# Three GpSimd dispatches in place of one, in the last two attention bodies of a hybrid block kernel

## Chip, cores, metric

One core of one Trainium2 chip runs the whole kernel. The metric is the device time of one execution in microseconds (us). Lower is better.

## What is computed

The input is x with 16 images of 128 channels and 16 x 16 pixels, float32. The reference, cut to what matters:

```python
x = x + conv4x4(group_norm(x))                 # one 4x4 filter for every channel
t = to_tokens(x)                               # 16 images, 256 tokens each, 128 channels
t = t + attention(layer_norm(t))               # 8 heads of 16, softmax over the 256 tokens
u = layer_norm(t)
logits = u @ router_w.T + router_b             # 8 experts
val, idx = top_k(logits, 2); weights = softmax(val)
for each token and each of its two experts e:
    h1, h2 = split(u @ fc1_w[e].T + fc1_b[e]);  y = (silu(h1) * h2) @ fc2_w[e].T + fc2_b[e]
t = t + sum of weights * y
```

## The kernel before

The program has three stages. Lead-in and attention run as numbered bodies, i = -5 to 17; a body works at several images at once. Body i does the softmax of image i, and for image n = i - 2 it adds the projected attention to the tokens (VectorE, L1425), takes mean and variance of every token (L1368, L1371, tile `mv`), normalises (L1391, tile `ln`) and has TensorE transpose the result (`second_norm`, L1821) and multiply it with the router's weights (`router`, L1828). Between variance and normalising stands GpSimd: it adds epsilon (L817, `ve`) and raises to the power -1/2 (L819, `rs`). VectorE's L1391 waits for that on the semaphore `ln2_rstd`. The images 14 and 15 are normalised in the bodies 16 and 17, which have no softmax of their own any more.

The images are routed in five batches of 3, 3, 3, 3 and 4. When a batch's slots are known, its token tiles (128 tokens) are sent to `rows_d` in DRAM, grouped by expert: one indirect DMA of GpSimd for each tile and each of its two choices, called a dispatch (L759). A batch of 3 images has 12. Before the second choices of a part of the batch are sent, an instruction on GpSimd (L756) adds 1 to a column of the tile, which must wait until the first choices of that part have landed (`dispatched`). The fourth batch (images 9 to 11) gets its slots in body 15.

Where dispatches stand in GpSimd's instruction stream is written out when the program is built. Every body from 5 on has three places, and `STORE_BATCHES` says how many dispatches of the waiting list each place takes: the first triple for bodies up to 15, the second for bodies 16 and 17 (`BUSY_TILL` = 16):

```python
return STORE_BATCHES[int(i >= BUSY_TILL)][place]
```

In bodies 16 and 17 all three places come behind `ve` and `rs` of that body. What is left when the bodies end is sent there, ahead of the first result:

```python
run_bodies(pool, body, between)
for b, j in dispatches_left:
    dispatch(b, j)
```

The expert stage follows: 71 tiles of 128 rows, in steps. For tile s SyncE loads rows from `rows_d`; TensorE transposes them (L1883), multiplies with the first weights (fc1, L1892), VectorE adds the bias (L1504, "hidden" below), ScalarE does silu (L1092), VectorE the gate (L1522), TensorE transposes the gate (L1887) and multiplies with the second weights (fc2, L1912), VectorE adds the second bias (L1516), and GpSimd scatters the result to DRAM (L863). Results lie in a ring of eight slots. The steps are interleaved: step s does fc1 of tile s and fc2 of tile s - 3. Image 15's `second_norm` stands in TensorE's and ScalarE's step 1, its `router` in step 2. The last batch (images 12 to 15) is routed during steps 3 to 9 and its 16 dispatches alternate with scatters from step 10 on. The loads of the tiles 0 to 28 need only the first three batches; the fourth batch's dispatches must have landed before tile 29 is loaded.

VectorE runs its instructions in the order of the program, too: it reaches the first hidden tile only after image 15's L1391.

Of the kernel before, what the change touches and what calls it, by code (L numbers as in the profile page):

```python
# [104 lines left out]
REFILL = 4  # L105
TABLE_FOUND, TABLE_TURNED = 17, 19
TURNED_IN = (13, 16)
STORE_BATCHES = ((1, 2, 1), (1, 1, 1))
BUSY_TILL = IMAGES


# [33 lines left out]
def build(nc, x, conv_kernel, w_qkv, w_out, b_out, router_w, router_b, fc1_w, fc1_b, fc2_w, fc2_b,  # L145
          c_first, c_route, out):
    ctx = ExitStack()
    with ctx:
# [504 lines left out]
        def _(pool):  # L653
# [108 lines left out]
            def at_once(i, place):  # L762

                return STORE_BATCHES[int(i >= BUSY_TILL)][place]

# [1204 lines left out]
```

## Time and profile before

| what | us |
|---|---|
| median of 3 runs (lowest to highest) | 402.66 (397.35 to 403.37) |
| the profiled execution, its own time | 401.25 |
| its span, first to last instruction | 399.3 |

The profiled execution has 1.95 us outside its span. Mean granted TensorE clock over the span is 0.952 of full speed. Times in the rows are counted from the span's start. "Idle before <-X" is how long the engine stood still ahead of the instruction and what it was released by; "issue" means that it waited for nothing that the profile shows.

### The profile page before, as it was taken

The numbers are of one execution on the slowest core, as the hardware profiler recorded it, in microseconds if no ns is written. First come the engines' busy times: TensorE is split into PE (matmuls) and PEld (weight loads), VectorE is DVE, ScalarE is ACT, GpSimd is POOL, SyncE is SP. The second block draws the span as 40 slices with busy tenths as digits, with TensorE's granted clock in tenths as the row PEclk, the third lists the DMA queues.
The fourth block names the chain that finished last, engine by engine and source line by source line (L and its number), as shares of the span: only waits on it lengthen the run. The fifth ranks groups of instructions, "written<-read, shape, count | busy, mean of one in ns | idle before, by whom it ended". The sixth has DMA issues, their size and how long they took to land.

```text
span 399.3 us, 8898 instructions
## 1 busy us (share of the span) xinstructions
PE 335.0 (84%) x2563; PEld 235.0 (59%) x2564; DVE 294.9 (74%) x823; ACT 222.8 (56%) x581; POOL 207.4 (52%) x310
## 2 busy tenths in 40 slices
PE   0788688999999898997779779889898799999642
PEld 0677455777677666765556554556575467776521
DVE  4863757888888787878777575768876588889882
ACT  1365436677766676666656645445454455555541
POOL 4361210321144647854744878637777777665610
PEclk9999959999999999999999997989999999999955
DMA  7955576555567677677651023312344233329561
GB/s 242 264 167 171 173 210 170 174 168 159 151 185 205 177 201 208 165 214 186 184 178 37 26 63 79 81 54 78 83 129 98 68 108 90 93 76 272 200 213 59
DMA packets 57081, 58.48 MB, mean 146 GB/s; under 512 B 7256, under 2 KB 48736, under 8 KB 57040
## 3 DMA queue, kind: packets, MB, share of 16 engines
q1 hardware_dynamic: 52720, 49.09, 43.8%
q0 software_dynamic: 4320, 8.89, 6.8%
q8 instruction: 20, 0.33, 0.3%
q14 instruction: 21, 0.17, 0.1%
HBM read 35.50 MB, written 22.45 MB: 145 GB/s over the span
## 4 chain that ended last, share of the span: by engine, by line
PE 34%; DMA 23%; SPq 16%; DVE 12%; issue 6%; ACT 4%; POOL 3%; DVEq 0%; POOLq 0%
DMA parts_d<-qk_parts 15%; SPq L547 12%; PE score_pair L1892 10%; PE bank L1912 5%; DMA qk_rows<-parts_d 3%; PE bank L1659 3%; PE bank L1887 2%; DVE x_all L1504 2%; POOL rows_d L759 2%; PE score_pair L1614 2%; PE bank L1717 2%; SPq L553 1%; SPq L555 1%; PE max_pair L1633 1%; DVE tok L1482 1%
## 5 line engine op out<-in xcount | busy, mean ns | idle before, releaser
L1348 DVE TENSOR_REDUCE neg_max<-max_pair 128x4 f32<-128x1024 f32 x64 | 78.3, 1224 | 36.9 <-PE max_pair L1633 36.8
L863 POOL DMA_INDIRECT results_d<-qk_parts,y_index x71 | 69.7, 982 | 35.1 <-ACT y_index L900 16.3
L945 ACT ACTIVATE probs<-score_pair 128x1024 f32<-128x1024 f32 x64 | 65.5, 1023 | 25.3 <-PE score_pair L1619 24.8
L1892 PE MATMUL score_pair<-w,x_all 128*128 x142 | 75.5, 614 | 0.3 <-ACT x_all L900 0.3
L759 POOL DMA_INDIRECT rows_d<-ln_all,slot x64 | 66.2, 1035 | 16.7 <-issue 12.5
L1912 PEld LDWEIGHTS bank<-w,x_all 128*128 128x128 f32 x284 | 42.7, 193 | 34.1 <-issue 33.6
L1092 ACT ACTIVATE x_all<-x_all 128x256 f32<-128x256 f32 x71 | 29.5, 415 | 52.6 <-DVE x_all L1504 51.7
L1504 DVE TENSOR_TENSOR x_all<-score_pair,b 128x512 f32<-128x512 f32 x71 | 49.0, 690 | 4.8 <-PE score_pair L1892 1.9
L1522 DVE TENSOR_TENSOR x_all<-x_all 128x256 f32<-128x256 f32 x71 | 30.3, 427 | 21.4 <-ACT x_all L1092 20.7
L1912 PE MATMUL bank<-w,x_all 128*128 x284 | 44.0, 278 | 0.7 <-ACT logits L900 0.6
L1633 PE MATMUL max_pair<-qk_rows 64*128 64x256 f32 x256 | 29.0, 305 | 13.5 <-DVE neg_max L1348 6.8
L1619 PE MATMUL score_pair<-qk_rows 64*128 64x256 f32 x256 | 38.5, 379 | 0.0
L1659 PE MATMUL bank<-probs,v_aug 128*32 128x256 f32 x512 | 35.1, 393 | 1.9 <-ACT shift L900 1.7
L1887 PE MATMUL bank<-first_consts,x_all 128*128 128x128 f32 x142 | 28.1, 280 | 5.6 <-DVE x_all L1522 5.4
L1633 PEld LDWEIGHTS max_pair<-qk_rows 64*128 64x128 f32 x256 | 19.8, 189 | 17.8 <-DVE neg_max L1348 8.9
L1614 PE MATMUL score_pair<-shift,pick 64*128 64x512 bf16 x128 | 25.4, 394 | 3.1 <-ACT probs L945 2.8
L803 POOL TENSOR_SCALAR ve<-mv 128x2 f32<-128x2 f32 x16 | 3.7, 234 | 45.6 <-DVE mv L1371 45.5
L900 ACT ACTIVATE x_all<-bank 128x256 f32<-128x256 f32 x71 | 26.7, 376 | 0.1
L1619 PEld LDWEIGHTS score_pair<-qk_rows 64*128 64x128 f32 x256 | 25.5, 196 | 1.8
L1391 DVE TENSOR_SCALAR ln<-tok,mv,rs 128x128 f32<-128x128 f32 x64 | 20.0, 365 | 4.5 <-POOL rs L805 2.2
L1516 DVE TENSOR_TENSOR qk_parts<-bank,b 128x128 f32<-128x128 f32 x71 | 20.2, 284 | 4.2 <-PE bank L1912 2.6
L1712 PE MATMUL bank<-xnT,band 128*128 128x128 f32 x128 | 21.2, 290 | 2.1 <-DVE band L1181 1.8
(183 smaller groups left out, 646.7 us busy)
## 6 DMA issues: line engine op xcount, KB each, us to landing
qk_rows<-parts_d SPq DMA_DIRECT2D x128, 128.0 KB
parts_d<-qk_parts SPq DMA_DIRECT2D x32, 256.0 KB
x_all<-rows_d SPq DMA_DIRECT2D x71, 64.5 KB, 1.9
qk_rows<-results_d SPq DMA_DIRECT2D x16, 256.0 KB, 4.6
x_all<-in_x_dram SPq DMA_DIRECT2D x4, 512.0 KB, 6.9
parts_d<-qk_parts SPq DMA_DIRECT2D x16, 128.0 KB
b<-in_L_ffn_fc_b_dram SPq DMA_DIRECT2D x8, 256.0 KB, 5.1
out_dram<-ln_all SPq DMA_DIRECT2D x16, 128.0 KB
```

Source lines behind the costliest of these rows:

```text
L547: sp.dma_start(rows, src[q, a * DIM_HEAD:(a + PARTS) * DIM_HEAD, odd:HEADS:2, :]).then_inc(qk_in, 16)
L759: pool.indirect_dma_start(rows_d, bass.IndirectOffsetOnAxis(ap=slot[:, k, tile:tile + 1], axis=0), ln2_all[:, n, h, :], None).then_inc(dis ...
L863: pool.indirect_dma_start(results_d, bass.IndirectOffsetOnAxis(ap=y_index[:, ring:ring + 1], axis=0), y_sb[:, ring, :], None).then_inc(y_o ...
L945: nc.scalar.activation(probs[:, 2 * p:2 * p + 2, :, :].rearrange("p o a t -> p (o a t)"), score_pair[:, :, :].rearrange("p o t -> p (o t)" ...
L1348: dve.tensor_reduce(neg_max[:, (r + ahead) % RING, :, :, p], max_pair[:, :, :].rearrange("p o (a j) -> p o a j", a=HALVES), AX.X, ALU.max, ...
L1504: dve.tensor_tensor(hb[:, ring, :], bank[ring][:, :], b1[:, bass.ds(e, 1), :].rearrange("p o f -> p (o f)"), ALU.add).then_inc(hb_ready, 1)
L1619: mm = pe.matmul(score_pair[:, odd, a * HW:(a + 1) * HW], k_rows[at, r, p, a * P:(a + 1) * P].bitcast(F32R), q_rows[at, r, p, :].bitcast(F ...
L1633: mm = pe.matmul(max_pair[:, odd, a * HW:(a + 1) * HW], q_rows[at, s, p, a * P:(a + 1) * P].bitcast(F32R), k_rows[at, s, p, :].bitcast(F32 ...
L1659: mm = pe.matmul(pv_bank[k * V_COLS:(k + 1) * V_COLS, g * HW:(g + 1) * HW], v_aug[:, s, a, h, :], probs[:, h, a, :], start=(a == 0), stop= ...
L1887: mm = pe.transpose(bank[4 + ring][:, k * P:(k + 1) * P], gate[:, ring, k * P:(k + 1) * P], ident[:, :])
L1892: pe.matmul(bank[ring][:, :], xdT[:, ring, :], w1[:, bass.ds(e, 1), :].rearrange("p o f -> p (o f)"), start=True, stop=True).then_inc(fc1_ ...
L1912: mm = pe.matmul(bank[6 + 1 - ring][:, 0:C], gateT[:, 1 - ring, k * P:(k + 1) * P], w2[:, bass.ds(e, 1), k, :].rearrange("p o d -> p (o d) ...
```

## The change

One number triple: in the bodies 16 and 17 each of the three places takes up to three dispatches where it took one.

```diff
-STORE_BATCHES = ((1, 2, 1), (1, 1, 1))
+STORE_BATCHES = ((1, 2, 1), (3, 3, 3))
```

Of the fourth batch's 12 dispatches one goes out in body 15 in both. GpSimd's stream between image 14's and image 15's `rs` (names: `ve`, `rs` as above, `ln_all` the column that L756 counts up), before:

```order
L817 TENSOR_SCALAR ve<-mv 128x2 [waits ln2_mv]
L819 TENSOR_TENSOR rs<-ve,minus_half 128x2 [waits ln2_ve]
L759 DMA rows_d<-ln_all,slot 34688x129 x3
L817 TENSOR_SCALAR ve<-mv 128x2 [waits ln2_mv]
L819 TENSOR_TENSOR rs<-ve,minus_half 128x2 [waits ln2_ve]
```

The same stretch of GpSimd's stream, now:

```order
L817 TENSOR_SCALAR ve<-mv 128x2 [waits ln2_mv]
L819 TENSOR_TENSOR rs<-ve,minus_half 128x2 [waits ln2_ve]
L759 DMA rows_d<-ln_all,slot 34688x129 x5
L756 TENSOR_SCALAR ln_all<-ln_all 128x2 [waits dispatched3_0]
L759 DMA rows_d<-ln_all,slot 34688x129 [waits index_next]
L759 DMA rows_d<-ln_all,slot 34688x129
L756 TENSOR_SCALAR ln_all<-ln_all 128x4 [waits dispatched3_1]
L759 DMA rows_d<-ln_all,slot 34688x129 [waits index_next]
L759 DMA rows_d<-ln_all,slot 34688x129
L817 TENSOR_SCALAR ve<-mv 128x2 [waits ln2_mv]
L819 TENSOR_TENSOR rs<-ve,minus_half 128x2 [waits ln2_ve]
```

Six dispatches and both counting instructions have moved from behind image 15's `ve` and `rs` to ahead of them.

GpSimd's stream from image 15's `rs` to the first scatters (L863), before:

```order
L759 DMA rows_d<-ln_all,slot 34688x129 x2
L756 TENSOR_SCALAR ln_all<-ln_all 128x2 [waits dispatched3_0]
L759 DMA rows_d<-ln_all,slot 34688x129 [waits index_next]
L759 DMA rows_d<-ln_all,slot 34688x129
L756 TENSOR_SCALAR ln_all<-ln_all 128x4 [waits dispatched3_1]
L759 DMA rows_d<-ln_all,slot 34688x129 [waits index_next]
L759 DMA rows_d<-ln_all,slot 34688x129 x3
L863 DMA results_d<-qk_parts,y_index 10112x128 [waits y_ready,index_ready] x9
```

The same place of GpSimd's stream, now:

```order
L759 DMA rows_d<-ln_all,slot 34688x129 x2
L863 DMA results_d<-qk_parts,y_index 10112x128 [waits y_ready,index_ready] x9
L714 TENSOR_TENSOR r_s<-r_s,r_next 128x64 [waits region_set,rank_read]
L715 TENSOR_TENSOR r_two<-r_one,r_s 128x128 [waits pool_step]
L863 DMA results_d<-qk_parts,y_index 10112x128 [waits y_ready,index_ready] x2
```

Two dispatches instead of eight stand between image 15's `rs` and the first scatter. The streams of TensorE, VectorE, ScalarE and SyncE are the same in both kernels.

## Rows read from the trace of the kernel before

**Rows 1.** Busy time by stage: us, then PE, PEld, DVE, ACT, POOL (instructions), PEclk, DMA share, GB/s.

```profile
236.00:262.00 26.00, 21.00 (x91) 12.86 (x92) 17.45 (x53) 11.94 (x46) 18.71 (x22) 0.86 0.31 80
...
318.00:374.00 56.00, 55.45 (x307) 39.15 (x307) 47.68 (x116) 32.64 (x138) 37.09 (x39) 1.00 0.48 142
```

**Rows 2.** Chain that ended last, 225 to 262 us: start, us, what.

```profile
236.01 0.73 POOL rs L819
...
240.35 2.07 PE score_pair L1892 x2
```

**Rows 3.** Timeline of GpSimd, 195 to 260 us: start, us, what [idle before <-releaser].

```profile
239.63 0.96 POOL L759 DMA_INDIRECT rows_d<-ln_all,slot  x1 [0.30 <-issue]
240.61 0.25 POOL L817 TENSOR_SCALAR ve<-mv 128x2 f32<-128x2 f32 x1
240.94 0.72 POOL L819 TENSOR_TENSOR rs<-ve,minus_half 128x2 f32<-128x2 f32 x1
241.85 1.12 POOL L759 DMA_INDIRECT rows_d<-ln_all,slot  x1 [0.19 <-issue]
243.28 0.97 POOL L759 DMA_INDIRECT rows_d<-ln_all,slot  x1 [0.30 <-issue]
...
247.14 0.25 POOL L756 TENSOR_SCALAR ln_all<-ln_all 128x4 f32<-128x4 f32 x1
...
250.29 0.97 POOL L759 DMA_INDIRECT rows_d<-ln_all,slot  x1 [0.30 <-issue]
...
253.00 0.97 POOL L863 DMA_INDIRECT results_d<-qk_parts,y_index  x1 [0.30 <-issue]
```

**Rows 4.** Line L759, the 64 dispatches: from issue to landing.

```profile
DMA to landing us min/median/max: 2.3/2.7/7.6
```

**Rows 5.** Timeline of VectorE, 224 to 266 us.

```profile
239.50 0.30 DVE L1371 BATCH_NORM_AGGREGATE mv<-st 128x2 f32<-128x6 f32 x2
241.70 0.60 DVE L1391 TENSOR_SCALAR ln<-tok,mv,rs 128x128 f32<-128x128 f32 x2 [1.89 <-POOL rs L819]
242.62 0.69 DVE L1504 TENSOR_TENSOR x_all<-score_pair,b 128x512 f32<-128x512 f32 x1 [0.32 <-PE score_pair L1892]
...
244.49 0.69 DVE L1504 TENSOR_TENSOR x_all<-score_pair,b 128x512 f32<-128x512 f32 x1 [0.27 <-PE score_pair L1892]
...
246.75 0.69 DVE L1504 TENSOR_TENSOR x_all<-score_pair,b 128x512 f32<-128x512 f32 x1
...
248.27 0.68 DVE L1504 TENSOR_TENSOR x_all<-score_pair,b 128x512 f32<-128x512 f32 x1
...
259.90 0.69 DVE L1504 TENSOR_TENSOR x_all<-score_pair,b 128x512 f32<-128x512 f32 x1 [0.23 <-DVE r_one L1219]
```

**Rows 6.** Timeline of TensorE, 228 to 262 us.

```profile
242.43 1.92 PE L1892 MATMUL score_pair<-w,x_all 128*128 x2
244.14 0.64 PE L1821 MATMUL bank<-first_consts,ln 128*128 128x128 f32 x2
...
246.55 1.02 PE L1892 MATMUL score_pair<-w,x_all 128*128 x2
```

**Rows 7.** Busy time in single microseconds, columns as in rows 1.

```profile
236.00:237.00 1.00, 0.34 (x2) 0.20 (x2) 0.80 (x3) 0.00 (x0) 0.80 (x2) 1.00 0.00 0
237.00:238.00 1.00, 0.66 (x6) 0.57 (x6) 0.38 (x2) 0.48 (x2) 1.00 (x1) 0.94 0.48 99
...
244.00:245.00 1.00, 1.00 (x7) 0.86 (x6) 0.73 (x2) 0.19 (x1) 0.65 (x3) 0.65 0.20 66
...
261.00:262.00 1.00, 0.01 (x1) 0.04 (x2) 0.93 (x4) 0.57 (x4) 0.45 (x1) 0.89 0.00 0
...
265.00:266.00 1.00, 1.00 (x7) 0.81 (x7) 0.31 (x1) 0.00 (x0) 0.59 (x1) 0.91 0.12 33
```

**Rows 8.** Timeline of GpSimd, 251 to 345 us.

```profile
269.04 0.97 POOL L863 DMA_INDIRECT results_d<-qk_parts,y_index  x1 [0.73 <-ACT y_index L900]
```

**Rows 9.** Chain that ended last, 262 to 320 us.

```profile
314.64 2.46 DMA results_d<-qk_parts,y_index
```

## The prediction

> **What bounds the kernel now.** I read the busy time by stage first, then the chain that ended last, then the timelines of GpSimd, VectorE and TensorE at the border between attention and experts, because the order of instructions differs between the two kernels only there, and only on GpSimd. By stage the reader is to see that no engine is full from 236 to 262 us (TensorE 21.00 of 26, VectorE 17.45, GpSimd 18.71), so that this stretch is a sequence of waits, and that from 318 us on TensorE is full (55.45 of 56) [rows 1]. A delay made at the border is therefore not worked off later unless something between 262 and 318 us swallows it. The chain runs through the border and touches GpSimd's `rs` on its way to the first fc1 [rows 2].
>
> The border in detail. Image 15's variance is ready on VectorE at 239.80 (239.50 + 0.30) [rows 5]. GpSimd is then still in the third of three dispatches, which ends at 240.59, and begins `ve` at 240.61, without idle time: here GpSimd is already late, by 0.8 us. `rs` ends at 241.66 [rows 3], and VectorE, which stood idle for 1.89 us on it, normalises from 241.70 to 242.30 [rows 5]. The first hidden tile follows at 242.62; that one waited for TensorE. So image 15's `rs` has about 0.3 us of slack before it holds up VectorE's first expert instruction, and TensorE, which comes to the transposes of image 15 at 244.14 [rows 6], has some 1.8 us.
>
> **The change, part by part.** Removed: five dispatches that stood behind the bodies, directly ahead of the first scatter. Added: the same five, plus a reshuffle of three more, inside the bodies. The number of instructions is the same. What counts is which of them now stand ahead of image 15's `ve` and `rs`: nine dispatches instead of three, and the two counting instructions.
>
> *Delay of `rs`.* The six moved dispatches and the two counting instructions took 8.44 us in the trace of before, from 241.85 to the start of the next dispatch at 250.29 [rows 3]. In the new place the first of them has no `rs` ahead of it and should take 0.97 instead of 1.12, and `ve` follows a dispatch after 0.02 us where a dispatch follows after 0.30; with the 0.30 ahead of the first, 0.30 + 8.44 - 0.15 - 0.28 = 8.31. So `ve` starts at about 248.9 and VectorE normalises from 250.0 to 250.6. Bounds: the second counting instruction waits for four first choices to land. Before, it ran 3.86 us after the issue of the last of these (243.28 to 247.14) and did not wait; the order within the moved piece is the same, so the distance is too. The median landing is 2.7 and the longest 7.6 us [rows 4], so the wait costs 0 as I take it, and at most 3.7.
>
> *What is queued behind.* On GpSimd nothing that is late: two dispatches and then the first scatter, at about 253 as before (253.00). On VectorE the normalising of image 15 blocks the whole expert stage: hidden tile 0 comes behind it in the program. TensorE has fc1 of the tiles 0 and 1 done by then and stops in step 1 at the transposes of image 15; ScalarE waits in step 0 for hidden tile 0. So everything stands.
>
> *What the stall pays back.* The 0.32 us that hidden tile 0 waited for TensorE goes: -0.3. Hidden tile 1 came 1.87 us after tile 0, since it waited for a slow fc1 (1.92 us); with that fc1 already done the pace is VectorE's and ScalarE's own, as between the tiles 2 and 3, 1.52 us (246.75 to 248.27) [rows 5]: -0.35. Together 8.31 - 0.65 = 7.7 us.
>
> *TensorE's clock.* In the trace TensorE was busy for 0.34 of the microsecond from 236 and 0.66 of the next, and in it the granted clock fell to 0.50, that is 1.2 GHz; it came back to 2.4 GHz between 244 and 245. A second such stretch lies between 261 to 262, where TensorE was busy for 0.01, and 265 to 266 [rows 7]. After the change TensorE stands from about 244.8 to 250.6, longer than in either. I expect a low clock when it starts again, for some 3 to 7 us as in these two stretches. fc1 shows 1.92 at the low level and 1.02 at the high one [rows 6]. A step that runs freely takes 1.52 us, and I estimate twice that, 3.04, at the low level. From hidden tile 3 to tile 8 a step takes 11.63 / 5 = 2.33 us, since VectorE also routes the last batch there (248.27 to 259.90) [rows 5]. So the price is 0 if the clock returns before step 3, and 1.52 + (3.04 - 2.33) = 2.2 if steps 3 and 4 both run low. I take 0.85, nearer the lower end, since the next rows of this kind (the stretch from 261) show the clock back soon after work begins. The page "TensorE: Matmul & The Clock Gate" of the Trainium skill (Part 1) says that an array that has been idle is put to half rate and gets its full rate only after sustained work; the two stretches above agree with it (1.00 to 0.50 and back), and by that rule the stall costs twice, 8.5 in all, where 7.7 would be the sum without it.
>
> *Does anything swallow it?* From 269.04 on GpSimd has dispatches of the last batch and scatters alternately and is the slow engine until the chain leaves it at 314.64 + 2.46 [rows 8, 9]. But the scatter that opens this stretch waited 0.73 us for ScalarE's index, so GpSimd starts its busy stretch when the expert steps let it, and starts later by the whole delay. I take nothing off.
>
> *The sum.* 8.31 - 0.65 + 0.85 = 8.5 us. Against the profiled execution: 401.25 + 8.5 = 409.75. That execution lies 1.41 below the median of 402.66, and the changed kernel's runs will be compared with such a median, so I forecast 402.66 + 8.5 = 411.2.
>
> **Rivals.**
>
> 1. *Partly swallowed.* Before, GpSimd reached the first scatter only at 253.00 with no wait of its own [rows 3]; it ran behind. After, it is ready for it at the same time, while the results come 8 us later; the lag is gone, and if GpSimd's backlog rather than the steps set the pace up to 314, the part that was lag (about 4 us) would not be lost. Time: 402.66 + 4.5 = 407. Against it: the idle 0.73 at 269.04 [rows 8] shows that the lag had been made up before the busy stretch. Chance 0.14.
> 2. *The clock stays low through steps 3 to 8.* The waits between those steps leave TensorE idle for about a third of the time (1.52 of 2.33 us). If that work does not raise the clock, five steps take 3.04 us in place of 2.33, 0.7 us more each: 8.5 + 3.5 = 12.0, so 414.7. In the trace the clock came back in the middle of such work, at 244 to 245 [rows 7], which speaks against it. A wait on a late landing (up to 3.7 us) would look the same in time. Chance 0.10.
> 3. *Not slower: the first scatters were what held the experts.* Five dispatches of 0.97 + 0.30 us, 6.4 us, no longer stand behind the bodies. If the result ring of eight slots were full because of the late first scatter, the change would give up to 6.4 us back: 396.3. It decides only if the ninth result waited for the first scatter to land; that result is scattered at 269.04 and the first scatter was issued at 253.00 [rows 3, 8], 16 us apart, where dispatches land in 2.7 [rows 4]. It would also need `rs` not to matter, against the 1.89 us of VectorE [rows 5]. Chance 0.03.
> 4. *Nothing happens,* 402.7: dispatches cost GpSimd little when many follow each other. The trace has them follow each other at 0.97 + 0.30 us in a row [rows 3], so this hardly holds. The Trainium skill's page "DMA: Bandwidth & Descriptors" (Anatomy of one DMA) calls the generation of descriptors small and says that many can be sent before the added cost shows; the 0.97 us of every one of these dispatches differs, and the measurement decides. Chance 0.03.
>
> **How the numbers follow.** About 2% is what a measurement of this kernel can tell from no change: 8.05 us here. The forecast's own case has 0.70; its delays run from 7.4 to 10, and with runs of before as far apart as 397.35 and 403.37, I put 0.50 of it beyond 2% and 0.20 within. Rival 1 (0.14) and 4 (0.03) are within, rival 2 (0.10) is slower, rival 3 (0.03) faster. So slower 0.60, within 2% 0.37, faster 0.03. The range reaches from between rival 1 and the median to just short of rival 2: 404.5 to 414.5.
>
> **What the changed profile would show.** Right: GpSimd's timeline has nine dispatches without a gap between image 14's and image 15's `rs`; VectorE's L1391 for image 15 has about 10 us of idle time before it, released by `rs`; TensorE is idle for some 6 us in step 1; the first hidden tile is about 8 us later, and so are the first scatter after a wait for a result, GpSimd's busy stretch and the end. The granted clock is 0.50 after the stall. Wrong: if the first hidden tile is late by less than 6 us (then the sum for `rs` fails); if it is late by 8 but the end by less than 6 (then something swallows, rival 1); or if the counting instruction shows a wait (then 8.31 is too small).

## The result and the profile after

| | before | with the change |
|---|---|---|
| median of the runs, us | 401.87 (397.35 to 403.37, 4 runs) | 413.18 (407.77 to 420.06, 4 runs) |
| ratio, 95% interval | | 1.0254 [1.0144, 1.0364] |
| profiled execution, own time; span | 401.25; 399.3 | 407.77; 405.8 |

The kernel became slower. A second set of runs (experiment 5) gives 1.021 [1.016, 1.026]. Both intervals lie above 1 and contain 1.02: that the change costs time is settled, whether it costs more than 2% is not.

The two profiled executions differ by 6.52 us only. Executions of one kernel differ by some us in the stages ahead of the border: image 15's variance is complete at 236.32 (236.02 + 0.30) in this profile of the change and at 248.45 in a second one (experiment 5); in the profile before it was 239.80 [rows 5]. So the times below are counted from that moment, called "the variance". The ratios leave out executions that were slow as a whole (414.23 and 420.06 us here, and the profiled ones of experiments 3 and 5, whose variance comes late, at 244.79 and 248.45 us), so a ratio isn't the quotient of the medians beside it.

GpSimd's timeline of the changed kernel (start, us, what, [idle before <-releaser]), which answers to [rows 3, 8]:

```profile
232.82 0.72 POOL L819 TENSOR_TENSOR rs<-ve,minus_half 128x2 f32<-128x2 f32 x1
233.74 1.12 POOL L759 DMA_INDIRECT rows_d<-ln_all,slot  x1 [0.19 <-issue]
...
242.80 0.25 POOL L756 TENSOR_SCALAR ln_all<-ln_all 128x4 f32<-128x4 f32 x1
...
244.67 0.97 POOL L759 DMA_INDIRECT rows_d<-ln_all,slot  x1 [0.30 <-issue]
245.71 0.22 POOL L817 TENSOR_SCALAR ve<-mv 128x2 f32<-128x2 f32 x1
246.01 0.72 POOL L819 TENSOR_TENSOR rs<-ve,minus_half 128x2 f32<-128x2 f32 x1
...
248.35 0.97 POOL L759 DMA_INDIRECT rows_d<-ln_all,slot  x1 [0.30 <-issue]
256.46 0.96 POOL L863 DMA_INDIRECT results_d<-qk_parts,y_index  x1 [7.14 <-ACT y_index L900]
...
274.88 0.96 POOL L863 DMA_INDIRECT results_d<-qk_parts,y_index  x1 [0.89 <-ACT y_index L900]
```

Nine dispatches and two counting instructions run from 233.74 on without waiting for anything; the next dispatch follows after 0.30 us ("issue"), and the counting instruction at 242.80 does not wait. Image 15's `ve` starts at 245.71, 9.39 us after the variance, where it was 0.81. Afterwards GpSimd has nothing to do for 7.14 us, until ScalarE has the index of the first result.

VectorE's timeline of the changed kernel, which answers to [rows 5]:

```profile
236.02 0.30 DVE L1371 BATCH_NORM_AGGREGATE mv<-st 128x2 f32<-128x6 f32 x2
246.77 0.60 DVE L1391 TENSOR_SCALAR ln<-tok,mv,rs 128x128 f32<-128x128 f32 x2 [10.45 <-POOL rs L819]
247.69 0.69 DVE L1504 TENSOR_TENSOR x_all<-score_pair,b 128x512 f32<-128x512 f32 x1 [0.32 <-issue]
...
249.21 0.68 DVE L1504 TENSOR_TENSOR x_all<-score_pair,b 128x512 f32<-128x512 f32 x1
...
251.89 0.69 DVE L1504 TENSOR_TENSOR x_all<-score_pair,b 128x512 f32<-128x512 f32 x1 [0.45 <-PE score_pair L1892]
...
254.80 0.69 DVE L1504 TENSOR_TENSOR x_all<-score_pair,b 128x512 f32<-128x512 f32 x1 [1.31 <-PE score_pair L1892]
...
266.40 0.69 DVE L1504 TENSOR_TENSOR x_all<-score_pair,b 128x512 f32<-128x512 f32 x1 [0.23 <-DVE r_one L1219]
```

VectorE stands idle for 10.45 us on `rs` (1.89 before). Then the five hidden tiles 0, 1, 2, 3 and 8 follow. Tiles 2 and 3 waited 0.45 and 1.31 us for TensorE, which they did not do before. TensorE's timeline, which answers to [rows 6], and its busy time in single microseconds, with columns as in [rows 7]:

```profile
247.43 0.69 PE L1821 MATMUL bank<-first_consts,ln 128*128 128x128 f32 x2 [8.59 <-DVE ln L1391]
...
249.83 1.92 PE L1892 MATMUL score_pair<-w,x_all 128*128 x2
...
252.92 1.74 PE L1892 MATMUL score_pair<-w,x_all 128*128 x2
...
255.26 1.02 PE L1892 MATMUL score_pair<-w,x_all 128*128 x2
```

```profile
242.00:243.00 1.00, 0.00 (x0) 0.00 (x0) 0.00 (x0) 0.00 (x0) 0.97 (x2) 1.00 0.21 66
244.00:245.00 1.00, 0.00 (x0) 0.00 (x0) 0.00 (x0) 0.00 (x0) 0.70 (x2) 0.55 0.10 33
...
247.00:248.00 1.00, 0.57 (x3) 0.50 (x3) 0.68 (x3) 0.00 (x0) 1.00 (x1) 0.50 0.00 0
...
254.00:255.00 1.00, 1.00 (x6) 0.62 (x6) 0.20 (x1) 0.00 (x0) 0.00 (x0) 0.83 0.00 0
255.00:256.00 1.00, 1.00 (x6) 0.65 (x5) 0.72 (x3) 0.47 (x2) 0.00 (x0) 1.00 0.26 66
```

TensorE stands still for 8.59 us. The granted clock falls to 1.2 GHz while it stands, and is back at 2.4 GHz only between 254 and 255, some 7 us after the restart; the fc1 of tile 2 (1.92 us) and most of that of tile 3 (1.74) run at the low level, the next (1.02) at the high one.

The chain that ended last now leads through GpSimd's dispatches (start, us, what; DVEq is VectorE's sequencer, and L458 loads the expert numbers of the next tiles from the table):

```profile
244.67 0.97 POOL rows_d L759
...
245.71 0.23 POOL ve L817
...
246.01 0.73 POOL rs L819
...
246.85 0.52 DVEq L458
...
247.69 0.70 DVE x_all L1504
...
253.13 1.54 PE score_pair L1892 x2
```

The `rs` in the chain of before was image 14's [rows 2]; image 15's was not on it. Now it is, with all nine dispatches ahead of it.

In all profiles of this study, in us after the variance (of before, for example: `ve` 240.61 - 239.80 = 0.81; the end 399.3 - 239.80 = 159.5):

| kernel | dispatches ahead of `rs` | `ve` | hidden tile 0 | hidden tile 8 | end of span | ratio to before [95%] |
|---|---|---|---|---|---|---|
| before | 3 | 0.81 | 2.82 | 20.10 | 159.5 | 1 |
| change | 9 | 9.39 | 11.37 | 30.08 | 169.5 | 1.0254 [1.0144, 1.0364] |
| 1, two at each place | 6 | 5.26 | 7.23 | 25.19 | 165.2 | 1.0153 [1.0074, 1.0232] |
| 2, all behind `rs` | 0 | 0.09 | 2.66 | 20.17 | 159.0 | 0.9997 [0.9961, 1.0034] |
| 3, memsets ahead | 3 | 8.57 | 10.55 | 29.73 | 168.7 | 1.0200 [1.0127, 1.0272] |
| 4, TensorE kept busy | 9 | 9.13 | 11.11 | 28.02 | 166.5 | 1.0194 [1.0123, 1.0265] |
| 5, the change again | 9 | 9.39 | 11.37 | 30.36 | 170.6 | 1.0210 [1.0160, 1.0260] |
| 6, eleven ahead | 11 | 11.41 | 13.40 | 32.48 | 171.3 | 1.0310 [1.0249, 1.0372] |

From the variance to the end the change costs 9.98 us, and it costs as much by hidden tile 8 (9.98).

### The profile page after: what moved, and what is told of

It is laid out like the page before. It is cut to its first block, busy times and chain, and to the rows that moved or that the text cites. A ratio compares the mean times of both kernels' runs of the same rounds, so it can differ in the third digit from the quotient of the medians.

```text
span 405.8 us, 8898 instructions
## 1 busy us (share of the span) xinstructions
PE 333.8 (82%) x2563; PEld 234.6 (58%) x2564; DVE 294.5 (73%) x823; ACT 222.6 (55%) x581; POOL 206.5 (51%) x310
## 4 chain that ended last, share of the span: by engine, by line
PE 29%; DMA 20%; DVE 16%; SPq 14%; issue 8%; POOL 8%; ACT 3%; DVEq 1%; POOLq 0%
DMA parts_d<-qk_parts 14%; SPq L547 11%; PE score_pair L1892 10%; POOL rows_d L759 5%; PE bank L1912 5%; DMA qk_rows<-parts_d 3%; PE bank L1887 3%; DVE neg_max L1348 2%; PE bank L1659 2%; DVE x_all L1504 2%; SPq L553 1%; SPq L555 1%; DVE tok L1482 1%; ACT x_all L1092 1%; DMA taps<-in_L_conv_kernel_dram 1%
## 5 line engine op out<-in xcount | busy, mean ns | idle before, releaser
L863 POOL DMA_INDIRECT results_d<-qk_parts,y_index x71 | 69.5, 978 | 45.2 <-ACT y_index L900 22.9
L1892 PE MATMUL score_pair<-w,x_all 128*128 x142 | 74.6, 608 | 0.6 <-ACT x_all L900 0.6
L759 POOL DMA_INDIRECT rows_d<-ln_all,slot x64 | 65.9, 1030 | 16.7 <-issue 12.5
L1712 PE MATMUL bank<-xnT,band 128*128 128x128 f32 x128 | 22.1, 299 | 2.0 <-DVE band L1181 1.8
L1887 PEld LDWEIGHTS bank<-first_consts,x_all 128*128 128x128 f32 x142 | 17.3, 143 | 10.0 <-DVE x_all L1522 9.8
```

The costliest lines, as they stand in the source:

```text
L759: pool.indirect_dma_start(rows_d, bass.IndirectOffsetOnAxis(ap=slot[:, k, tile:tile + 1], axis=0), ln2_all[:, n, h, :], None).then_inc(dis ...
L863: pool.indirect_dma_start(results_d, bass.IndirectOffsetOnAxis(ap=y_index[:, ring:ring + 1], axis=0), y_sb[:, ring, :], None).then_inc(y_o ...
L1887: mm = pe.transpose(bank[4 + ring][:, k * P:(k + 1) * P], gate[:, ring, k * P:(k + 1) * P], ident[:, :])
L1892: pe.matmul(bank[ring][:, :], xdT[:, ring, :], w1[:, bass.ds(e, 1), :].rearrange("p o f -> p (o f)"), start=True, stop=True).then_inc(fc1_ ...
```

## The experiments

The theory: image 15's `rs` waits behind GpSimd's dispatches, VectorE waits for `rs`, and the whole expert stage waits for VectorE. The rivals, numbered here for the experiments: (1) a part is swallowed later; (2) sending the batch early costs by itself, by its traffic or by three dispatches in a row; (3) the dispatches ahead of the first scatter hold the expert stage; and, for the slow start, that it is not the clock.

**1. Two at each place.**

```diff
-STORE_BATCHES = ((1, 2, 1), (3, 3, 3))
+STORE_BATCHES = ((1, 2, 1), (2, 2, 2))
```

> Two dispatches at each place: six dispatches and one counting instruction stand ahead of image 15's rs, against three before the change and nine and two with it. Counted from the end of image 15's variance (L1371) to hidden tile 8 (L1504), which took 20.1 us before and 30.1 us with the change. Theory (image 15's rs waits for GpSimd, and all that follows moves with it): ve starts 0.8 + 3 x 1.27 + 0.5 = 5.1 us after the variance; variance to hidden tile 8 takes 20.1 + 4.3 = 24.4 us, up to 26 if the granted clock is low at the restart; the time is 4 to 6 us above the kernel before (ratio 1.010 to 1.015). Rival 1 (the late scatter or GpSimd's busy stretch swallows a part): the same delay at hidden tile 8, but less than half of it at the end. Rival 2 (sending the batch early costs by itself, wherever rs stands): as with the change, about 30 us and 1.025.

Median 409.66 us, ratio 1.0153 [1.0074, 1.0232]. VectorE's normalising of image 15 in this kernel:

```profile
249.32 0.60 DVE L1391 TENSOR_SCALAR ln<-tok,mv,rs 128x128 f32<-128x128 f32 x2 [6.30 <-POOL rs L819]
```

Three dispatches fewer and one counting instruction fewer than with the change take 4.15 us off the wait (10.45 to 6.30). `ve` is at 5.26 (expected 5.1) and hidden tile 8 at 25.19 (expected 24.4 to 26). Rival 2 expected about 30. At the end the delay is 5.7 us (165.2 - 159.5), so nothing is given back, where rival 1 expected less than half of the delay to be left; the median lies 6.71 us above that of before (402.95), a little over the expected 4 to 6. The delay grows with the number of dispatches ahead of `rs`.

**2. All eleven behind `rs`, three at a time.**

```diff
-STORE_BATCHES = ((1, 2, 1), (3, 3, 3))
+STORE_BATCHES = ((1, 2, 1), (0, 0, 0), (3, 3, 3))
-                return STORE_BATCHES[int(i >= BUSY_TILL)][place]
+                return STORE_BATCHES[max(0, i - BUSY_TILL + 1)][place]
```

> No dispatch in body 16, three at each place of body 17: the same three at a time, but all eleven behind image 15's rs. Theory: ve follows the variance within 0.2 us (0.8 before); hidden tile 0 then waits for fc1 or for VectorE's own sequencer; variance to hidden tile 8 takes 19.3 to 20.1 us; the first scatter waits on the same eleven dispatches as before; ratio 0.995 to 1.003. Rival 2 (three dispatches in a row cost by themselves): slower by 1 to 2.5%. Rival 3 (the dispatches ahead of the first scatter are what holds the expert stage): the first scatter comes no earlier, so the time is that of before, but then the change itself should have been faster, which it was not.

Median 401.79 us, ratio 0.9997 [0.9961, 1.0034]. VectorE's normalising and first hidden tile, then GpSimd's first scatter:

```profile
243.04 0.66 DVE L1391 TENSOR_SCALAR ln<-tok,mv,rs 128x128 f32<-128x128 f32 x2 [1.14 <-POOL rs L819]
244.56 0.69 DVE L1504 TENSOR_TENSOR x_all<-score_pair,b 128x512 f32<-128x512 f32 x1 [0.86 <-PE score_pair L1892]
```

```profile
258.53 0.97 POOL L863 DMA_INDIRECT results_d<-qk_parts,y_index  x1 [0.30 <-issue]
```

Three at a time cost nothing when `rs` stands ahead of them: that half of rival 2 falls. What early traffic costs this run can't say, since the dispatches go out later here; that is for experiment 3. `rs` being 0.72 us earlier than before gains 0.16 us at hidden tile 0, which now waits 0.86 us for fc1, and nothing by tile 8 (20.17, expected at most 20.1). And the first scatter, behind eleven dispatches where the kernel before had eight (the expectation says the same eleven), comes 16.6 us after the variance (258.53 - 241.90), where it was 13.2 before (253.00 - 239.80) [rows 3], late by GpSimd's own queue ("issue") and without loss of time: rival 3 falls.

**3. No dispatch moved; GpSimd busy with something else.** The kernel before, and ahead of image 15's `ve`, 16 fills of a table that has no readers any more.

```diff
+                if isinstance(n, int) and n == IMAGES - 1:
+                    pool.wait_ge(conv_ps, IMAGES)
+                    for _ in range(16):
+                        then(pool.memset(band[:, :], 0.0))
                 if live(n):
                     stand_alone(pool, ln2_mv, (n + 1) * HALVES, waits)
```

> The kernel before with its own order of dispatches; ahead of image 15's ve GpSimd fills a table that is no longer used 16 times, about 8.3 us of GpSimd's time and no transfer. Theory (only GpSimd's being busy counts): ve starts 8.5 to 9.5 us after the variance, variance to hidden tile 8 takes 28 to 31 us, ratio 1.018 to 1.03, as with the change, although not one dispatch stands elsewhere. Rival 2 (the traffic or the landing of the early dispatches is what costs): 20 to 21 us and 1.00. Rival 1: the eight dispatches behind rs now reach the first scatter 8 us later too, so nothing is given back, and the time is above that of the change by up to 3 us.

Median 410.59 us, ratio 1.0200 [1.0127, 1.0272]. GpSimd's fills and VectorE's normalising of image 15:

```profile
245.70 7.57 POOL L818 MEMSET band<- 128x384 f32 x16
```

```profile
254.42 0.60 DVE L1395 TENSOR_SCALAR ln<-tok,mv,rs 128x128 f32<-128x128 f32 x2 [9.63 <-POOL rs L823]
```

The fills, which move nothing over a queue, cost what the moved dispatches cost: VectorE idle for 9.63 us, hidden tile 8 at 29.73. Not one dispatch stands elsewhere. Counted from `ve`, hidden tile 8 comes after 21.16 us here (29.73 - 8.57) and after 20.69 with the change (30.08 - 9.39), so the traffic and the landings of early dispatches add nothing: the other half of rival 2 falls. The eight dispatches behind `rs` are sent 8 us later too, and that adds nothing: the end, at 168.7, is 0.8 us earlier than with the change. The upper end of that expectation (up to 3 us more) did not come.

**4. TensorE kept busy during the stall.** The change, and in step 1:

```diff
                 if isinstance(s, int) and s == 1:
+                    for _ in range(8):
+                        pe.matmul(pv_bank[:, :], ident[:, :], w1[:, 0, :], start=True, stop=True)
                     second_norm(IMAGES - 1)
```

> The change, and in step 1, ahead of image 15's transposes, TensorE multiplies into a bank that nobody reads, eight times 128x512 (about 7 us at the high clock), so that it does not stand idle while it waits. Theory (the waits of hidden tiles 2 and 3 on fc1, 0.45 and 1.31 us with the change, are the low clock): the granted clock stays 1.00 from the stall to step 4, these two waits go, variance to hidden tile 8 takes 28.0 to 28.5 us in place of 30.1, and the time lies 1.0 to 2.0 us below that of the change (ratio about 1.020). Rival (the steps are late because work has piled up on TensorE and ScalarE at the restart, not because of the clock): still 29.5 to 30.5 us. If the eight multiplications overrun the stall, image 15's transposes start late, which the trace would show.

Median 408.84 us, ratio 1.0194 [1.0123, 1.0265]. TensorE's added work (the profile lists the eight as 16) and image 15's transposes, a microsecond at the restart (columns as in [rows 7]), and VectorE's hidden tiles 0, 2, 3 and 8:

```profile
242.40 7.34 PE L1897 MATMUL bank<-w,first_consts 128*128 128x512 f32 x16
249.58 0.38 PE L1821 MATMUL bank<-first_consts,ln 128*128 128x128 f32 x2
```

```profile
249.00:250.00 1.00, 1.00 (x5) 0.40 (x3) 0.69 (x1) 0.13 (x1) 0.69 (x2) 1.00 0.00 0
```

```profile
249.15 0.69 DVE L1504 TENSOR_TENSOR x_all<-score_pair,b 128x512 f32<-128x512 f32 x1 [0.32 <-issue]
...
252.92 0.69 DVE L1504 TENSOR_TENSOR x_all<-score_pair,b 128x512 f32<-128x512 f32 x1
...
254.43 0.68 DVE L1504 TENSOR_TENSOR x_all<-score_pair,b 128x512 f32<-128x512 f32 x1
...
266.06 0.69 DVE L1504 TENSOR_TENSOR x_all<-score_pair,b 128x512 f32<-128x512 f32 x1 [0.23 <-DVE r_one L1219]
```

The granted clock was low when the added work began (0.50 from 242 to 243) and rose during it; it is at its high level when image 15's work starts, and the waits of tiles 2 and 3 are gone. The added work overran the stall a little: VectorE had normalised by 248.82 and the transposes came at 249.58. Even so, hidden tile 8 is at 28.02 instead of 30.08 (28.0 to 28.5 expected). Of these 2.06 us, 0.26 were there before the restart (`ve` at 9.13 instead of 9.39). From hidden tile 0 to tile 8 it is 16.91 us (266.06 - 249.15) against 18.71 with the change (266.40 - 247.69): 1.8 us of the change's cost are the low clock after the stall. The gain shows in the trace; the ratio's interval overlaps that of the change, so by whole times alone it would not be settled.

**5. The change again.**

> The change itself once more. Theory: ve of image 15 starts 9.1 to 9.4 us after the variance, hidden tile 0 11.1 to 11.4 us after it; the part that is free to vary is the wait on fc1 of hidden tiles 2 and 3, 0 to 2.2 us, by where the granted clock comes back; so variance to hidden tile 8 takes 28.0 to 30.5 us; ratio 1.020 to 1.027. Rival (the waits of hidden tiles 2 and 3 were an accident of one execution): 28.0 us.

Median 412.13 us, ratio 1.0210 [1.0160, 1.0260]. `ve` and hidden tile 0 are at 9.39 and 11.37 again, to a hundredth. GpSimd's image 14's `rs` and image 15's `ve`, then VectorE's hidden tiles 2 and 3:

```profile
244.95 0.72 POOL L819 TENSOR_TENSOR rs<-ve,minus_half 128x2 f32<-128x2 f32 x1
...
257.84 0.22 POOL L817 TENSOR_SCALAR ve<-mv 128x2 f32<-128x2 f32 x1
```

```profile
264.01 0.69 DVE L1504 TENSOR_TENSOR x_all<-score_pair,b 128x512 f32<-128x512 f32 x1 [0.44 <-PE score_pair L1892]
...
267.11 0.69 DVE L1504 TENSOR_TENSOR x_all<-score_pair,b 128x512 f32<-128x512 f32 x1 [1.50 <-PE score_pair L1892]
```

The waits on fc1 come again (0.44 and 1.50, after 0.45 and 1.31; in experiment 6, too, they are 0.45 and 1.50), so they were no accident of one execution.

**6. All eleven ahead.**

```diff
-STORE_BATCHES = ((1, 2, 1), (3, 3, 3))
+STORE_BATCHES = ((1, 2, 1), (5, 5, 1))
```

> All eleven dispatches ahead of image 15's rs, none behind it. Theory: two dispatches more than with the change, 2 x 1.27 = 2.5 us: ve starts 11.7 to 11.9 us after the variance, hidden tile 0 13.6 to 13.9 us, hidden tile 8 31 to 33 us; the time is 11 to 13 us above the kernel before, ratio 1.027 to 1.032. Rival (the delay saturates, since the longer stall lets others catch up): as with the change, 30 us and 1.025.

Median 415.81 us, ratio 1.0310 [1.0249, 1.0372]. VectorE's normalising of image 15:

```profile
254.78 0.60 DVE L1391 TENSOR_SCALAR ln<-tok,mv,rs 128x128 f32<-128x128 f32 x2 [12.47 <-POOL rs L819]
```

Two dispatches more add 2.02 us to the wait, and `ve` (11.41) and hidden tile 0 (13.40) come 0.3 and 0.2 us ahead of what was expected. That is because the variance itself came 0.5 us later after image 14's `rs` than with the change (4.0 against 3.5 us): from image 14's `rs` to `ve` it is 15.42 us (253.72 - 238.30) against 12.89 (245.71 - 232.82), 2.53 more, where 2.5 was expected. Hidden tile 8 is at 32.48, within 31 to 33. The delay does not saturate.

None of these kernels beats the kernel before; experiment 2 equals it.

## Why the prediction was right, and where its terms were off

It forecast 411.2 us, slower, by 8.5 us; measured were 413.18 and, in the second set, 412.13. The medians differ by 11.31 us in the first set (from 401.87) and by 9.42 in the second (from 402.71); the profiles, by 9.98 from the variance on.

- *Delay of `rs`, 8.31 us.* From image 14's `rs` to image 15's `ve` it is 12.89 us (245.71 - 232.82) against 4.60 before (240.61 - 236.01) [rows 2, 3], 8.29 more. Seen from the variance it is 8.58 (9.39 - 0.81), since the variance came 0.3 us sooner after image 14's `rs` in this execution. The counting instructions did not wait, as taken.
- *What is queued behind.* VectorE idle for 10.45 us and all else standing, as foretold. TensorE's idle time was 8.59, not some 6: fc1 of tiles 0 and 1 took 1.12 and 1.02 us here, at the high clock, where it was 2.07 and 1.92 before, and were done early. That is not the change's doing: in experiment 4 they took 2.07 and 1.92 again. The sentence that the first scatter comes at about 253 as before was wrong and did not agree with its own text: GpSimd was ready for it, but the result and its index were not, and it was issued 20.1 us after the variance against 13.2.
- *Payback, -0.65 us.* Half of it failed. Hidden tile 1 follows tile 0 after 1.52 us where it was 1.87, as expected. But the 0.32 us between the normalising and hidden tile 0 did not go: it stands there in the change too, released by "issue", and in experiments 1 and 3 to 6. It is VectorE's own: the chain of the changed kernel has 0.52 us of its sequencer at L458 there, the loading of the expert numbers from the table. So `rs` had no slack of 0.3 us, either. The row of before that named TensorE [rows 5] was read too trustingly: in that profile fc1 ended at 242.42 [rows 2], and the two releases came within about a tenth of a microsecond. From `ve` to hidden tile 0 it is 1.98 us where it was 2.01, so the whole payback is -0.38 in place of -0.65.
- *TensorE's clock, +0.85 us.* That the stall lowers the clock and that the low clock costs time was right; the term was too small, about half of what it cost. The waits of tiles 2 and 3 are 0.45 + 1.31 = 1.76 us, and experiment 4 takes 1.80 us off. The forecast put the price on the steps 3 and 4; it fell on the tiles 2 and 3, and tile 4 follows tile 3 as it did before (1.96 and 1.98 us). From tile 2 to tile 3 it is 2.91 us, near the 3.04 estimated for a step at the low level. The choice of 0.85 leaned on the shorter of the two low stretches of before; the low clock lasted some 7 us beyond the restart, nearer to the longer one, which is some 6 us [rows 7]. The Trainium skill's "TensorE: Matmul & The Clock Gate" (Part 1) says what the trace shows, that an array left idle begins again at half rate; the sum with that rule, 8.5, was nearer than 7.7 without it.
- *Nothing swallows it.* Right: 9.98 us at hidden tile 8 and 9.98 at the end. That the two agree to a hundredth is chance. From tile 8 to the end the eight profiles take 138.4 to 140.2 us, whatever the delay ahead. GpSimd's busy stretch opens with a scatter that waited 0.89 us for its index, as before [rows 8]; it is 9.32 us later, not 9.98. Ahead of it, from hidden tile 9 to 10, the kernel before took 4.02 us, with the clock low once more [rows 7], and the change 2.70, with the clock high.
- *The sum at tile 8*: 8.58 - 0.03 - 0.35 + 1.76 = 9.96, against 9.98 measured. The forecast's 8.5 was low by the clock (0.91), the payback (0.27) and 0.3 us of the variance, all in one direction.
- *The prediction's own rivals.* 1 falls by the row above, 2 because the clock was back within step 3, 3 by experiment 2, and 4 by the 0.95 to 1.12 us of every dispatch: nine in a row began 1.26 us apart or more. There the Trainium skill's "DMA: Bandwidth & Descriptors" (Anatomy of one DMA) calls the generation of descriptors small. The time that a dispatch held GpSimd was not small here; how much of it is that generation no run shows.

## What to carry to other kernels

When an engine that works through a queue also owes a small result to the critical path, put the small result ahead of the queue: the price of a burst is not its own time but what stands behind it. Look for the instruction that already starts without idle time behind such a burst, as `ve` did (0.02 us behind a dispatch): whatever is put ahead of it delays it. A stall can be charged twice, once as itself (some 8.6 us here) and once as the slow clock of TensorE after it (1.8 us). And where two releases come within a tenth of a microsecond, removing one gives next to nothing back.

## What was not expected of the hardware

A wait on GpSimd was repeated to a hundredth of a microsecond in two executions (`ve` at 9.39 and hidden tile 0 at 11.37 us after the variance), while the same kernel's whole times spread from 407.77 to 420.96 us. Counted from the variance that is in part luck, as TensorE and VectorE decide when it comes: in experiment 4, with the same stream on GpSimd, `ve` was at 9.13. Counted from image 14's `rs` it is 12.89 us in all three (245.71 - 232.82 with the change, 257.84 - 244.95 in experiment 5, 247.17 - 234.28 in experiment 4). Distances from a common event on the same engine settle what whole times can't.
